# A cross-attention kernel on eight cores: two query projections exchange their PSUM banks, and one product of the second output tile moves ahead of the last projection of the first

## Chip, cores and metric

The kernel runs on one Trainium2 chip as one program on 8 cores. Every core computes 256 of the 2,048 output rows by itself; the cores exchange nothing. The metric is the device time in microseconds (us) of the slowest core.

## The reference, cut to what matters

```python
def _gqa_forward(hidden_state, encoder_hidden_state, mask, Wq, bq, Wk, bk, Wv, bv, Wo, bo, gamma, beta):
    q = hidden_state @ Wq + bq              # (4, 512, 512)
    k = encoder_hidden_state @ Wk + bk      # (4, 64, 128)
    v = encoder_hidden_state @ Wv + bv
    ...
    scores = jnp.einsum('bkgld,bksd->bkgls', q, k) * scale      # 32 query heads, 8 key heads, head size 16
    scores = scores + mask[:, :, None, :, :]
    attn = jax.nn.softmax(scores, axis=-1)
    out = jnp.einsum('bkgls,bksd->bkgld', attn, v)
    out = out.transpose(0, 3, 1, 2, 4).reshape(b, l, H)
    x = out @ Wo + bo + hidden_state
    mu = jnp.mean(x, axis=-1, keepdims=True)
    var = jnp.var(x, axis=-1, keepdims=True)
    return (x - mu) * jax.lax.rsqrt(var + EPS) * gamma + beta
```

All inputs and the output are float32.

## The kernel before

A core has 256 tokens, in two tiles `t` of 128. The 32 query heads are taken in four groups `c` (0 to 3) of 8 heads, 128 rows each. Every engine runs a list of steps that is written out by hand, and semaphores join the lists; there is no scheduler. The steps of one group, with the engine that runs each:

- `queries(c)` (TensorE): four products into the bank `query_bank(c)` give the transposed queries. `copy_queries(c)` (ScalarE) adds the bias and copies them out; for groups 2 and 3 the copy is only the rounded part `q_hi`, and `low_queries(c)` (VectorE, line 581) computes the remainder `q_lo` from the same bank.
- `scores(c)`, for groups 2 and 3 `split_scores(c)` (TensorE, line 289: three products, the last with `q_lo`), then `peaks(c)` and `max_parts(c)` (VectorE, lines 522 to 534) for the row maxima, `shift(c)` (TensorE, line 301) to subtract them, and `exps(c)` (ScalarE, line 419).
- `outputs(c)` (TensorE, line 321): probabilities times values, with the sums of the softmax in an extra column. `invert_sums(c)` and `divide(c)` (VectorE, lines 546 and 551) normalise into `o_norm`.
- `turn_outputs(c)` (TensorE, line 336) transposes `o_norm`, for groups 0 to 2 into the bank `ps_w`. `o_high(c)` (ScalarE, line 445) copies the rounded part `o_hi` out, and `o_low(c)` (VectorE, line 556) the remainder `o_lo`. Group 3 goes tile by tile (`last_o_high`, line 450, and `last_o_low`, line 561).
- `project(c, t)` (TensorE) adds three products to the bank of tile `t`, `ps_y[:, t]`: `o_hi` with `wo_hi` (line 344), `o_hi` with `wo_lo` (line 345), `o_lo` with `wo_hi` (line 346). The bank is first filled by `place(t)` (ScalarE, line 441) with the residual rows plus `bo`, a sum that GpSimd makes (`res`, line 689).

After `project(3, t)` the tile is finished: `measure(t)` (VectorE, lines 632 and 634) takes mean and variance, GpSimd computes the reciprocal root (lines 696 and 698), `centre(t)` and `finish(t)` (VectorE, lines 638 and 647) scale, and SyncE stores. Between `measure(0)` and `centre(0)` VectorE runs `last_o_low(1)`, which `project(3, 1)` needs.

PSUM has eight banks here: four for the scores (`ps_s`), two for the output tiles (`ps_y`), one for values and outputs (`ps_o`), and `ps_w`, which holds in turn the queries of group 0, those of group 3, and the transposed outputs of groups 0 to 2. So `turn_outputs(0)` waits until `q_lo_ready` is 2, that is until VectorE has read the queries of group 3 out of `ps_w`. The order on TensorE around the change is:

```python
queries(3, range(1, NK)); outputs(1); turn_outputs(0); split_scores(3); shift(2)
turn_outputs(1); project(0, 0); outputs(2); shift(3); project(1, 0); turn_outputs(2)
outputs(3, tiles=(0,)); project(0, 1); project(2, 0); turn_outputs(3, (0,))
outputs(3, tiles=(1,)); project(3, 0); turn_outputs(3, (1,))
for c in range(1, NC): project(c, 1)
```

ScalarE's order over the same time is `copy_queries(3)`, `wo_high(2)` (line 454), `o_high(0)`, `place(0)`, `exps(2)`, `o_high(1)`, `place(1)`, `wo_high(3)`, `exps(3)`. VectorE's is `peaks(2)`, `max_parts(2)`, `low_queries(3)`, `invert_sums(1)`, `divide(1)`, `o_low(0)`, `peaks(3)`, `max_parts(3)`, `o_low(1)`, and so on. GpSimd adds the residual of both tiles once the maxima of group 2 are there (`between_maxima(2)`).

Of the kernel before, what the change touches and what calls it, by code (L numbers as in the profile page):

```python
# [14 lines left out]
P = 128  # L15
# [4 lines left out]
T = B * L // CORES  # L20
# [32 lines left out]
def cross_attention(nc, head, first, wq, wv, wo, x_n, vec, out):  # L53
    with ExitStack() as ctx:
# [131 lines left out]
            return ps_w[:, t * P:(t + 1) * P]  # L186

        def query_bank(c):
            return (ps_w[:], ps_y[:, 0, :], ps_y[:, 1, :], ps_w[:])[c]

        def rows_of(q):
            return slice(q * R, (q + 1) * R)
# [24 lines left out]
        def _(pe):  # L217
# [24 lines left out]
            def queries(c, ks=range(NK)):  # L242
                if c >= 2:
                    pe.wait_ge(wq_in[c - 2], 16)
                for k in ks:
                    if c == 0:
                        pe.wait_ge(first_in[k], 16)
                    ws = wq_sb[:, c - 2, k, :] if c >= 2 else first_sb[:, k, T + c * P:T + (c + 1) * P]
                    last = mm(query_bank(c)[:, 0:T], ws, first_sb[:, k, 0:T], start=k == 0 and c in (0, 3), stop=k == NK - 1, skip_group_check=True)  # L249
                    if k == NK - 1:  # L250
                        last.then_inc(q_done, 1)

# [51 lines left out]
            def outputs(c, quads=range(QPC), tiles=range(NT)):  # L304
                if c == 0:
                    pe.wait_ge(v_ready, 1)
                    pe.wait_ge(v_ones_ready, 1)
                elif c == 1:
                    pe.wait_ge(o_norm_done, NT)
                elif c == NC - 1:  # L310
                    pe.wait_ge(o_norm_done, NT * 2)
                for q in quads:

                    pe.wait_ge(exp_done, QPC * (c + 1) if c == NC - 2 else QPC * c + q + 1)
                    for t in tiles:
                        bank, at = output_place(c, t)
                        at += q * KPQ * VW
                        for half in range(2):
                            for j in range(2):
                                toks = slice(t * P + j * R, t * P + (j + 1) * R)  # L320
                                last = mm(bank[rows_of(j), at:at + KPQ * VW], probs[:, c, q, half, toks],  # L321
                                          v_blk[:, half, q].rearrange("p g v -> p (g v)"), start=half == 0, stop=half == 1,
                                          skip_group_check=True)
                        if q == QPC - 1:
                            last.then_inc(pv_done, 1)

            def turn_outputs(c, tiles=range(NT)):
                if c == 0:
                    pe.wait_ge(q_lo_ready, NC // 2)
                elif c < NC - 1:  # L330
                    pe.wait_ge(o_lo_done, NT * c)
                elif c == NC - 1:
                    pe.wait_ge(exp_done, QPC * NC)
                for t in tiles:
                    pe.wait_ge(o_norm_done, NT * c + t + 1)
                    nc.tensor.transpose(turned_place(c, t), o_norm[:, c, t, :], identity).then_inc(o_t_done, 1)  # L336

            def project(c, t):
                pe.wait_ge(wo_lo_ready, c + 1)
                if c == 0:  # L340
                    pe.wait_ge(placed, t + 1)
                pe.wait_ge(o_lo_done, NT * c + (t + 1 if c == NC - 1 else NT))
                oh, ol = (o[:, c, t * P:(t + 1) * P] for o in (o_hi, o_lo))
                mm(ps_y[:, t, :], oh, wo_hi[:, c, :], start=False, stop=False, skip_group_check=True)  # L344
                mm(ps_y[:, t, :], oh, wo_lo[:, c, :], start=False, stop=False, skip_group_check=True)  # L345
                last = mm(ps_y[:, t, :], ol, wo_hi[:, c, :], start=False, stop=c == NC - 1, skip_group_check=True)  # L346
                if c == NC - 1:
                    last.then_inc(y_done, 1)
# [50 lines left out]
            project(2, 0)  # L399
            turn_outputs(3, (0,))  # L400
            outputs(3, tiles=(1,))
            project(3, 0)
            turn_outputs(3, (1,))
            for c in range(1, NC):
                project(c, 1)

        @block.scalar
        def _(act):
            go = nc.scalar.activation

            def copy_queries(c):
                act.wait_ge(q_done, c + 1)
                out = q_sb[:, c, :] if c < NC // 2 else q_hi[:, c - NC // 2, :]
                go(out, query_bank(c)[:, 0:T], ACT.Identity, bias=early_sb[:, E_BQ + c:E_BQ + c + 1]).then_inc(q_ready, 1)

            def exps(c):
                for q in range(QPC):
                    act.wait_ge(shifted, QPC * c + q + 1)
                    go(probs[:, c, q].rearrange("p h n -> p (h n)"), ps_s[:, c % 2, q, :], ACT.Exp).then_inc(exp_done, 1)  # L419

            def keep_mask():

                act.wait_ge(mask_spread, 2 * NT)
                go(mask_sb[:].rearrange("p (h t n) -> p t h n", h=2, t=NT), ps_s[:, :, :, 0:P], ACT.Copy).then_inc(mask_kept, 1)

            def place_mask(c, q):

                if c == 1:
                    act.wait_ge(s_opened, 2 * QPC)
                    act.wait_ge(mask_kept, 1)  # L430
                else:
                    act.wait_ge(exp_done, QPC * (c - 2) + q + 1)
                go(ps_s[:, c % 2, q, :], mask_sb[:], ACT.Copy).then_inc(mask_placed, 1)  # L433

            def place(t):

                act.wait_ge(q_ready, t + 2)
                if t == 1:
                    act.wait_ge(q_lo_ready, 1)
                act.wait_ge(res_ready, t + 1)  # L440
                go(ps_y[:, t, :], res[:, t, :], ACT.Copy).then_inc(placed, 1)

            def o_high(c):
                act.wait_ge(o_t_done, NT * (c + 1))
                go(o_hi[:, c, :], ps_w[:, 0:T], ACT.Copy).then_inc(o_hi_done, NT)  # L445

            def last_o_high(t):
                c = NC - 1
                act.wait_ge(o_t_done, NT * c + t + 1)
                go(o_hi[:, c, t * P:(t + 1) * P], turned_place(c, t), ACT.Copy).then_inc(o_hi_done, 1)  # L450

            def wo_high(c):
                act.wait_ge(wo_in[c * 2 // NC], 16)
                go(wo_hi[:, c, :], wo_raw[:, c, :], ACT.Copy).then_inc(wo_hi_ready, 1)  # L454


            act.wait_ge(zeroed, 2)
            go(warm[:, 1:2], warm[:, 0:1], ACT.Exp)
            act.wait_ge(head_in, 16)
            for q in range(QPC):  # L460
                go(neg_pick[:, q, :].rearrange("p (g s) -> p g s", g=KPQ),  # L461
                   early_sb[:, E_VHEAD:E_VHEAD + KPQ].rearrange("p (g s) -> p g s", s=1).broadcast_to([P, KPQ, HALF]),
                   ACT.Copy, scale=early_sb[:, E_NEG + q:E_NEG + q + 1]).then_inc(neg_pick_ready, 1)

            keep_mask()
            act.wait_ge(mask_kept, 1)
            go(ps_s[:, 0, 0, :], mask_sb[:], ACT.Copy).then_inc(first_mask_placed[0], 1)
            place_mask(1, 0)
            place_mask(1, 1)
            copy_queries(0)  # L470
            copy_queries(1)
            act.wait_ge(vt_done, 1)
            go(vt_rep[:].rearrange("p h (g s) -> p h g s", g=KPQ),
               ps_o[:, 0:S].rearrange("p (h o s) -> p h o s", h=2, o=1).broadcast_to([P, 2, KPQ, HALF]),
               ACT.Identity, bias=early_sb[:, E_BV:E_BV + 1]).then_inc(vt_repeated, 1)
            exps(0)
            wo_high(0)
            copy_queries(2)
            for q in range(QPC):
                place_mask(2, q)  # L480
            wo_high(1)
            exps(1)
            for q in range(QPC):
                place_mask(3, q)
            copy_queries(3)
            wo_high(2)
            o_high(0)
            act.wait_ge(y_opened, NT)
            place(0)
            exps(2)  # L490
            o_high(1)
            place(1)
            wo_high(3)
            exps(3)
            o_high(2)
            for t in range(NT):
                last_o_high(t)


            act.wait_ge(centred_done, 1)  # L500
            act.wait_ge(rstd_done, 1)
            go(scaled[:], centred[:, 0, 0:D // 2], ACT.Copy, scale=rstd[:, 0:1]).then_inc(scaled_done, 1)
# [257 lines left out]
```

## Time and profile before

| what | value |
|---|---|
| median of 3 runs | 44.41 us (42.19 to 45.27) |
| profiled execution, its own time | 42.04 us |
| span of its slowest core (core 1) | 40.2 us |
| spans of the 8 cores | 39.5 to 40.2 us |
| busy, of the span: TensorE products | 32.4 us (81%) |
| busy: VectorE, ScalarE, GpSimd | 21.3, 18.4, 10.7 us (53%, 46%, 27%) |

The span runs from the first to the last instruction of a core; the time of an execution also holds what lies around it, here 42.04 - 40.2 = 1.84 us. All times of the trace count from the start of the span of the core that is named, core 1 where none is. A product is counted as busy from its start to its modelled end, and products overlap, so TensorE's busy share says little; the starts and the waits say more. In the rows PE is TensorE (PEld its weight load), DVE VectorE, ACT ScalarE, POOL GpSimd.

### The profile page before, as it was taken

To read this page: it belongs to the slowest core of one execution; us is meant where nothing else is said; L and a number is where in the kernel's file an instruction comes from. 1 tells how busy PE (TensorE), PEld (TensorE's weight loads), DVE (VectorE), ACT (ScalarE), POOL (GpSimd) and SP (SyncE) were. 2 spreads that over 40 slices of the span, in tenths; PEclk is the share of its full clock that TensorE was granted. 3 is DMA by queue.
4 is the path that set the end of the run, shared out by engine and by line. 5 is a ranking of instruction groups with operands and counts; after the bars stand their busy time and mean duration, and the time that the engine had idled before them with its cause. 6 is when DMAs were issued, how large, how long until landed. Compare 5 with 4: busy or idle time off the path is not lost.

```text
span 40.2 us, 760 instructions; the slowest of 8 cores (39.5 to 40.2 us)
## 1 busy us (share of the span) xinstructions
PE 32.4 (81%) x276; PEld 22.2 (55%) x276; DVE 21.3 (53%) x57; ACT 18.4 (46%) x37; POOL 10.7 (27%) x21
## 2 busy tenths in 40 slices
PE   1999679889899999999999699999999899700000
PEld 1333078385469858695786586495786676200000
DVE  0000026390008899857188959997080739897600
ACT  2920060991402607789995639997801120400000
POOL 4100020000000000065750399119930003486000
PEclk9999999999999999999999999999999999999855
DMA  0069969999899589999300000000000000003360
GB/s 0 0 162 298 326 159 257 294 298 249 206 208 145 159 320 406 422 332 373 126 0 0 0 0 0 0 0 0 16 0 8 0 0 0 0 0 122 139 241 20
DMA packets 2163, 5.31 MB, mean 132 GB/s; under 512 B 240, under 2 KB 496, under 8 KB 2160
## 3 DMA queue, kind: packets, MB, share of 16 engines
q1 hardware_dynamic: 2160, 5.27, 44.1%
q8 instruction: 2, 0.03, 0.3%
q14 instruction: 1, 0.01, 0.1%
HBM read 4.74 MB, written 0.52 MB: 131 GB/s over the span
## 4 chain that ended last, share of the span: by engine, by line
PE 51%; DMA 16%; DVE 14%; issue 3%; POOL 2%; SPq 2%; POOLq 1%; DVEq 1%; ACT 1%
DMA first_sb<-first 16%; PE ps_y L249 8%; PE ps_w L249 6%; PE ps_s L272 5%; PE ps_s L301 5%; PE ps_s L289 5%; PE ps_o L321 4%; PE ps_y L344 4%; DVE stats L632 3%; DVE half_max L522 3%; PE ps_y L346 3%; PE ps_y L345 3%; PE ps_s L321 3%; DVE y L647 2%; PE ps_w L336 2%
## 5 line engine op out<-in xcount | busy, mean ns | idle before, releaser
L665 POOL TENSOR_TENSOR wo_lo<-wo_raw,wo_hi 128x512 fp32r<-128x512 f32 x4 | 5.1, 1281 | 14.2 <-DVE max_rows L534 13.6
L522 DVE TRANSPOSE_TENSOR_REDUCE half_max<-ps_s 128x16 f32<-128x512 f32 x8 | 5.3, 695 | 4.2 <-PE ps_s L272 3.2
L419 ACT ACTIVATE probs<-ps_s 128x512 f32<-128x512 f32 x8 | 4.3, 593 | 1.5 <-PE ps_s L301 1.5
L344 PE MATMUL ps_y<-wo_hi,o_hi 128*128 128x512 f32 x8 | 3.7, 462 | 0.2 <-DVE o_lo L561 0.2
L433 ACT ACTIVATE ps_s<-mask_sb 128x512 f32<-128x512 f32 x6 | 3.3, 592 | 0.0
L345 PE MATMUL ps_y<-wo_lo,o_hi 128*128 128x512 f32 x8 | 3.2, 395 | 0.0
L346 PE MATMUL ps_y<-wo_hi,o_lo 128*128 128x512 f32 x8 | 3.2, 395 | 0.0
L689 POOL TENSOR_TENSOR res<-res,vec_sb 128x512 f32<-128x512 f32 x2 | 2.5, 1280 | 2.1 <-ACT wo_hi L454 2.1
L321 PEld LDWEIGHTS ps_o<-v_blk,probs 128*64 128x64 f32 x80 | 2.6, 137 | 0.8 <-issue 0.8
L321 PE MATMUL ps_o<-v_blk,probs 128*64 128x68 f32 x80 | 3.0, 226 | 0.0
L592 DVE COPY mask_pick<-early_sb 128x128 f32<-128x128 f32 x1 | 0.2, 229 | 5.3 <-DMA early_sb<-head 5.3
L249 PE MATMUL ps_w<-first_sb 128*128 128x256 f32 x8 | 2.6, 418 | 0.3 <-DMA first_sb<-first 0.3
L351 PE MATMUL ps_s<-zeros 128*128 128x512 bf16 x4 | 1.9, 628 | 0.9 <-POOL zeros L671 0.9
L454 ACT ACTIVATE wo_hi<-wo_raw 128x512 fp32r<-128x512 f32 x4 | 2.5, 627 | 0.0
L301 PE MATMUL ps_s<-max_rows,neg_pick 128*128 128x512 bf16 x8 | 2.5, 392 | 0.0
L249 PE MATMUL ps_y<-first_sb 128*128 128x256 f32 x8 | 2.5, 392 | 0.0
L272 PE MATMUL ps_s<-q_sb,k_blk 64*128 64x256 f32 x16 | 2.3, 400 | 0.2 <-issue 0.2
L249 PE MATMUL ps_w<-first_sb,wq_sb 128*128 128x256 f32 x8 | 2.2, 392 | 0.0
L450 ACT ACTIVATE o_hi<-ps_s 128x128 fp32r<-128x128 f32 x2 | 0.6, 279 | 3.4 <-PE ps_s L336 3.4
L461 ACT ACTIVATE neg_pick<-early_sb 128x128 bf16<-128x128 f32 x2 | 0.7, 394 | 3.0 <-DMA early_sb<-head 3.0
L556 DVE TENSOR_TENSOR o_lo<-ps_w,o_hi 128x256 fp32r<-128x256 f32 x3 | 1.2, 411 | 1.5 <-ACT o_hi L445 1.5
L344 PEld LDWEIGHTS ps_y<-wo_hi,o_hi 128*128 128x128 f32 x8 | 1.5, 187 | 1.0 <-issue 0.7
(79 smaller groups left out, 59.2 us busy)
## 6 DMA issues: line engine op xcount, KB each, us to landing
first_sb<-first SPq DMA_DIRECT2D x4, 256.0 KB, 6.6
wo_raw<-wo SPq DMA_DIRECT2D x2, 512.0 KB, 11.4
vec_sb<-vec SPq DMA_DIRECT2D x1, 768.0 KB, 13.0
wq_sb<-wq SPq DMA_DIRECT2D x2, 256.0 KB, 9.6
res<-x_n SPq DMA_DIRECT2D x1, 512.0 KB, 13.5
early_sb<-head SPq DMA_DIRECT2D x1, 472.0 KB, 4.5
wv_id_sb<-wv SPq DMA_DIRECT2D x1, 320.0 KB, 7.4
out<-y SPq DMA_DIRECT2D x1, 256.0 KB, 2.1
```

Of the source, the lines that this page charges most:

```text
L249: last = mm(query_bank(c)[:, 0:T], ws, first_sb[:, k, 0:T], start=k == 0 and c in (0, 3), stop=k == NK - 1, skip_group_check=True)
L272: last = mm(ps_s[:, c % 2, q, half * T:(half + 1) * T], k_blk[rows_of(q), half, :], q_sb[rows_of(q), c, :], start=False, stop=True, skip_g ...
L301: mm(ps_s[:, c % 2, q, :].rearrange("p (h n) -> p h n", h=2), neg_pick[:, q, :], rows, start=False, stop=True, skip_group_check=True).then ...
L321: last = mm(bank[rows_of(j), at:at + KPQ * VW], probs[:, c, q, half, toks], v_blk[:, half, q].rearrange("p g v -> p (g v)"), start=half == ...
L344: mm(ps_y[:, t, :], oh, wo_hi[:, c, :], start=False, stop=False, skip_group_check=True)
L345: mm(ps_y[:, t, :], oh, wo_lo[:, c, :], start=False, stop=False, skip_group_check=True)
L346: last = mm(ps_y[:, t, :], ol, wo_hi[:, c, :], start=False, stop=c == NC - 1, skip_group_check=True)
L419: go(probs[:, c, q].rearrange("p h n -> p (h n)"), ps_s[:, c % 2, q, :], ACT.Exp).then_inc(exp_done, 1)
L433: go(ps_s[:, c % 2, q, :], mask_sb[:], ACT.Copy).then_inc(mask_placed, 1)
L454: go(wo_hi[:, c, :], wo_raw[:, c, :], ACT.Copy).then_inc(wo_hi_ready, 1)
L522: v.tensor_reduce(half_max[:, q], ps_s[:, c % 2, q, :].rearrange("p (h n r) -> p h n r", h=2, r=BLK), AX.X, ALU.max, apply_transpose=True) ...
L665: gp.tensor_tensor(wo_lo[:, c, :], wo_raw[:, c, :], wo_hi[:, c, :].bitcast(F32), ALU.subtract).then_inc(wo_lo_ready, 1)
```

## The change

It has two parts.

1. `query_bank`: the queries of group 2 go into `ps_w` and those of group 3 into `ps_y[:, 1]`, the other way round than before. With it go the flag that opens the bank (`start`, now for groups 0 and 2), the wait of `turn_outputs(0)` (`q_lo_ready` 1 in place of 2, that is for the remainder of group 2 alone), and the waits of `place(1)` (for the queries and the remainder of group 3 in place of group 2).
2. `project` is split: `project_high(c, t)` is its first product. The one of group 1 and tile 1 stands between `outputs(3, tiles=(1,))` and `project(3, 0)`, and `project(1, 1)` later runs only its other two.

```diff
         def query_bank(c):
-            return (ps_w[:], ps_y[:, 0, :], ps_y[:, 1, :], ps_w[:])[c]
+            return (ps_w[:], ps_y[:, 0, :], ps_w[:], ps_y[:, 1, :])[c]
...
-                    last = mm(query_bank(c)[:, 0:T], ws, first_sb[:, k, 0:T], start=k == 0 and c in (0, 3), stop=k == NK - 1, skip_group_check=True)
+                    last = mm(query_bank(c)[:, 0:T], ws, first_sb[:, k, 0:T], start=k == 0 and c in (0, 2), stop=k == NK - 1, skip_group_check=True)
...
             def turn_outputs(c, tiles=range(NT)):
                 if c == 0:
-                    pe.wait_ge(q_lo_ready, NC // 2)
+                    pe.wait_ge(q_lo_ready, 1)
...
-            def project(c, t):
+            def project_high(c, t):
+                oh = o_hi[:, c, t * P:(t + 1) * P]
+                mm(ps_y[:, t, :], oh, wo_hi[:, c, :], start=False, stop=False, skip_group_check=True)
+
+            def project(c, t, high=True):
...
-                mm(ps_y[:, t, :], oh, wo_hi[:, c, :], start=False, stop=False, skip_group_check=True)
+                if high:
+                    project_high(c, t)
...
             outputs(3, tiles=(1,))
+            project_high(1, 1)
             project(3, 0)
             turn_outputs(3, (1,))
-            for c in range(1, NC):
+            project(1, 1, high=False)
+            for c in range(2, NC):
                 project(c, 1)
...
-                act.wait_ge(q_ready, t + 2)
+                act.wait_ge(q_ready, 2 * t + 2)
                 if t == 1:
-                    act.wait_ge(q_lo_ready, 1)
+                    act.wait_ge(q_lo_ready, 2)
```

Lines after the first edit of `project` shift: the three products of `project` are lines 340, 350 and 351 of the changed kernel (344, 345 and 346 before).

On TensorE, from the last products of the values (L239) to the scores of group 2 (L289), the destination of the query products (L249) changes and their places do not:

```order
 L239 MATMUL ps_o<-wv_id_sb,vt_rep 128x128 x2
 L301 MATMUL ps_s<-max_rows,neg_pick 128x512 x2
-L249 MATMUL ps_y<-first_sb,wq_sb 128x256 x4
+L249 MATMUL ps_w<-first_sb,wq_sb 128x256 x4
 L321 MATMUL ps_o<-v_blk,probs 64x68 x16
 L301 MATMUL ps_s<-max_rows,neg_pick 128x512 x2
-L249 MATMUL ps_w<-first_sb,wq_sb 128x256
+L249 MATMUL ps_y<-first_sb,wq_sb 128x256
 L289 MATMUL ps_s<-q_hi,k_hi 128x256 x4
```

The four products of group 2 (the first pair of marked rows) now write `ps_w`, and the first of group 3 (the second pair) writes `ps_y`.

On TensorE near the end, from the transpose of group 3, tile 0 (L336) over `outputs(3, tiles=(1,))` (L321) to the end of `project(1, 1)`, before the change:

```order
L336 MATMUL ps_s<-wv_id_sb,o_norm 128x128
L321 MATMUL ps_s<-v_blk,probs 64x68 x8
L344 MATMUL ps_y<-wo_hi,o_hi 128x512
L345 MATMUL ps_y<-wo_lo,o_hi 128x512
L346 MATMUL ps_y<-wo_hi,o_lo 128x512
L336 MATMUL ps_s<-wv_id_sb,o_norm 128x128
L344 MATMUL ps_y<-wo_hi,o_hi 128x512
L345 MATMUL ps_y<-wo_lo,o_hi 128x512
L346 MATMUL ps_y<-wo_hi,o_lo 128x512
```

and the same place after it:

```order
L336 MATMUL ps_s<-wv_id_sb,o_norm 128x128
L321 MATMUL ps_s<-v_blk,probs 64x68 x8
L340 MATMUL ps_y<-wo_hi,o_hi 128x512 x2
L350 MATMUL ps_y<-wo_lo,o_hi 128x512
L351 MATMUL ps_y<-wo_hi,o_lo 128x512
L336 MATMUL ps_s<-wv_id_sb,o_norm 128x128
L350 MATMUL ps_y<-wo_lo,o_hi 128x512
L351 MATMUL ps_y<-wo_hi,o_lo 128x512
```

The first of the two L340 is the product of group 1 and tile 1; it left the group of three behind the second transpose and stands in front of `project(3, 0)`.

## Rows read from the trace of the kernel before

**Rows 1.** Span and granted TensorE clock of each core
```profile
core 1: 40.2 us, clock 0.972
core 2: 40.1 us, clock 0.994
```

**Rows 2.** Chain that ended last: start us, length us, what
```profile
22.66 0.38 DVE q_lo L581
...
31.27 0.30 DVE o_lo L561
```

**Rows 3.** Timeline, 21.5 to 26 us: start, length, engine, line, [idle before <-releaser]
```profile
21.60 1.17 PE L321 MATMUL ps_o<-v_blk,probs 128*64 128x68 f32 x32
23.09 0.44 PE L336 MATMUL ps_w<-wv_id_sb,o_norm 128*128 128x128 f32 x2 [0.32 <-DVE q_lo L581]
24.11 0.42 DVE L556 TENSOR_TENSOR o_lo<-ps_w,o_hi 128x256 fp32r<-128x256 f32 x1 [0.39 <-ACT o_hi L445]
24.13 0.60 ACT L441 ACTIVATE ps_y<-res 128x512 f32<-128x512 f32 x1
24.36 0.63 PE L301 MATMUL ps_s<-max_rows,neg_pick 128*128 128x512 bf16 x2
24.80 1.09 ACT L419 ACTIVATE probs<-ps_s 128x512 f32<-128x512 f32 x2
25.94 1.17 PE L321 MATMUL ps_s<-v_blk,probs 128*64 128x68 f32 x32
```

**Rows 4.** Timeline, GpSimd at 22.8 us
```profile
22.75 1.27 POOL L689 TENSOR_TENSOR res<-res,vec_sb 128x512 f32<-128x512 f32 x1 [2.13 <-ACT wo_hi L454]
```

**Rows 5.** Timeline of core 2, 22.7 to 25.9 us
```profile
22.78 2.52 POOL L689 TENSOR_TENSOR res<-res,vec_sb 128x512 f32<-128x512 f32 x2 [2.64 <-DMA res<-x_n]
23.88 0.63 PE L301 MATMUL ps_s<-max_rows,neg_pick 128*128 128x512 bf16 x2
24.18 0.60 ACT L441 ACTIVATE ps_y<-res 128x512 f32<-128x512 f32 x1 [0.65 <-POOL res L689]
24.71 1.07 ACT L419 ACTIVATE probs<-ps_s 128x512 f32<-128x512 f32 x2
25.83 0.20 PEld L321 LDWEIGHTS ps_s<-v_blk,probs 128*64 128x64 f32 x4 [0.46 <-ACT probs L419]
```

**Rows 6.** Timeline of TensorE, 28.6 to 29.5 and 30.8 to 32.7 us
```profile
28.52 0.69 PE L321 MATMUL ps_o<-v_blk,probs 128*64 128x68 f32 x16
29.14 0.50 PE L344 MATMUL ps_y<-wo_hi,o_hi 128*128 128x512 f32 x1
29.48 0.40 PE L345 MATMUL ps_y<-wo_lo,o_hi 128*128 128x512 f32 x1
29.72 0.39 PE L346 MATMUL ps_y<-wo_hi,o_lo 128*128 128x512 f32 x1
...
30.85 0.69 PE L321 MATMUL ps_s<-v_blk,probs 128*64 128x68 f32 x16
31.70 0.47 PE L344 MATMUL ps_y<-wo_hi,o_hi 128*128 128x512 f32 x1 [0.16 <-DVE o_lo L561]
32.01 0.40 PE L345 MATMUL ps_y<-wo_lo,o_hi 128*128 128x512 f32 x1
```

**Rows 7.** Timeline from 32.7 us, VectorE and TensorE
```profile
32.74 0.70 DVE L632 BATCH_NORM_STATS2 stats<-ps_y 128x6 f32<-128x512 f32 x1 [0.62 <-PE ps_y L346]
33.58 0.26 DVE L561 TENSOR_TENSOR o_lo<-ps_s,o_hi 128x128 fp32r<-128x128 f32 x1
33.95 0.19 PEld L344 LDWEIGHTS ps_y<-wo_hi,o_hi 128*128 128x128 f32 x1 [0.24 <-issue]
34.52 0.40 PE L346 MATMUL ps_y<-wo_hi,o_lo 128*128 128x512 f32 x1
34.66 0.48 DVE L647 SCALAR_TENSOR_TENSOR y<-centred,rstd,vec_sb 128x256 f32<-128x256 f32 x1 [0.17 <-POOL rstd L698]
35.06 0.69 DVE L632 BATCH_NORM_STATS2 stats<-ps_y 128x6 f32<-128x512 f32 x1
```

## Prediction, made before the changed kernel ran

> **What bounds the kernel now.** I read the spans of the cores first [rows 1]: core 1 is the slowest with 40.2 us, core 2 ends 0.1 us before it. Then the chain that ended last [rows 2], which near the two edits goes through VectorE's `low_queries(3)` (22.66 us) and through VectorE's remainder of the turned outputs of group 3, tile 0 (31.27 us). Then the timeline at these two places [rows 3, 4, 6, 7], and the same stretch on core 2 [rows 5].
>
> The reader is to see an engine that hardly ever rests. TensorE shows two short gaps in the stretch that the change touches. The first: `outputs(1)` ends at 21.60 + 1.17 = 22.77 us, and the transposes (L336) start at 23.09, 0.32 us later, held by `q_lo` [rows 3]. The second: the output products of tile 1 end at 30.85 + 0.69 = 31.54 us and `project(3, 0)` starts at 31.70, 0.16 us later, held by `o_lo` [rows 6]. The change takes the wait of the first and puts a product in the second.
>
> The chain names an engine's own order where no other release is recorded, and at 25.94 us it is worth looking behind it. `outputs(2)` starts there, and the exponentials of group 2 end at 24.80 + 1.09 = 25.89 [rows 3]. So this step of TensorE hangs on ScalarE, and ScalarE's list before it holds `place(0)`, which waits for GpSimd's residual sum: that ends at 22.75 + 1.27 = 24.02 [rows 4], and `place(0)` starts at 24.13 [rows 3].
>
> **Part 1, the exchanged banks.** No instruction is added or removed; eight products and their readers change their bank. Every one keeps its shape, and I take their durations as unchanged: 0.
>
> What goes is the hold of the transposes. At another place where output products hand over to the next form, the follower starts 0.62 us after a set of 16 that is busy for 0.69 us, that is 0.07 us before the modelled end (28.52, 29.14) [rows 6]. So the transposes come at 22.77 - 0.07 = 22.70 instead of 23.09: 0.39 us earlier. Bounds of what is worth at the end: 0.39, and 0.
>
> What is late next, step by step. `split_scores(3)` needs the remainder of group 3, ready at 22.66 + 0.38 = 23.04 [rows 2], only in its last four products, so it follows the transposes: 0.39 earlier. `o_low(0)` starts at 24.11 after an idle 0.39 [rows 3], so VectorE was free at 23.72; it gains all 0.39 but no more. `shift(2)` (24.36) gains 0.39 too. ScalarE does not: `o_high(0)` ends earlier, but `place(0)` stays at 24.13, since the sum of GpSimd that it waits for stands behind nothing that moves. Queued behind `place(0)` are `exps(2)`, then `o_high(1)`, `place(1)`, `wo_high(3)`, `exps(3)`; for the exponentials TensorE's `outputs(2)` waits.
>
> How early can `exps(2)` then start? Core 2 already shows the case. There the residual arrives late by its transfer, `place(0)` waits openly for GpSimd and starts at 24.18, the products of `shift(2)` are finished at 23.88 + 0.63 = 24.51, and the first exponential starts at 24.71: 0.53 us behind the start of `place(0)` [rows 5]. `outputs(2)` follows at 25.83, 1.65 us behind `place(0)`. With core 1's `place(0)` at 24.13 that gives 24.66 and 25.78, against 24.80 and 25.94 before [rows 3]. Of the 0.39 us, 0.16 pass and 0.23 turn into a wait for `place(0)`.
>
> From 25.78 the order is as before and TensorE, VectorE and ScalarE hand over to each other as they did; VectorE's maxima of group 3 are earlier by more than that. I carry the whole 0.16 to the second place. On core 2 the gain is 0, because `place(0)` bound there before.
>
> **Part 2, the product put forward.** One 128x512 product moves; the count stays. It needs only `o_hi` of group 1, and sits where TensorE rested for 0.16 us. Shifted by part 1, the 16 output products start at 30.85 - 0.16 = 30.69, so the product starts at 30.69 + 0.62 = 31.31. After such output products a first projection keeps the next one away for 29.48 - 29.14 = 0.34 us [rows 6]. `project(3, 0)` can then start at 31.65; by its `o_lo` alone it would start at 31.70 - 0.16 = 31.54. That is 0.11 late. But its own first product took 32.01 - 31.70 = 0.31 us to the second [rows 6], and behind a product of the same kind I take 0.24 for it, as from the second to the third at 29.48 and 29.72 [rows 6]. The second product of `project(3, 0)` comes at 31.89 instead of 31.85: 0.04 us late, and so does `y_done` of tile 0. Nearest rows from both sides: 0 if the product fits the gap, up to its busy time, 0.47 to 0.50 [rows 6], less the gap, which is 0.50 - 0.16 = 0.34. I take 0.04, the value by the starts, since products overlap and their busy time is not what they keep the next one away.
>
> The other side gives nothing back. Tile 1 has one product less behind the transpose, some 0.24 us. But `project(3, 1)` waits for VectorE: `last_o_low(1)` ends at 33.58 + 0.26 = 33.84, the load behind it starts at 33.95 after an idle 0.24 [rows 7]. That instruction stands behind `measure(0)`, which `project(3, 0)` releases. The 0.24 us only lengthen that idle time. And even `y_done` of tile 1, at 34.52 + 0.40 = 34.92, is earlier than VectorE wants it: `measure(1)` starts at 35.06, right behind `finish(0)` of 34.66 [rows 7]. So the end follows `project(3, 0)`, not the last product.
>
> For the inserted product the Trainium skill has another price (TensorE: Matmul & The Clock Gate, Back-to-back issue gap): a warm 512-column product holds the next one off by N/2.4 + 2.5 ns, 0.216 us, where the rows above show 0.34 for the first after output products. By that figure `project(3, 0)` would start at 31.53, in time for its `o_lo`, and the 0.04 us would go; the sum would be 0.16 instead of 0.12 on core 1.
>
> **Sum.** Core 1: 0.16 - 0.04 = 0.12 us earlier, span 40.08. Core 2: 0 - 0.04, span 40.14, now the slowest. So the slowest core gains 40.2 - 40.1 = 0.1 us: the execution of 42.04 becomes 41.94, 0.24% less. The profiled execution lies 2.37 us below the median of the runs shown, 44.41, and 0.15 below the fastest of them, 42.19. The predicted time is on the scale of that median: 44.41 x 41.94 / 42.04 = 44.3 us.
>
> **The rivals.**
>
> A, all of the hold passes (0.39 less 0.04): the execution takes 42.04 - 0.35 = 41.69. It needs exponentials that start with the earlier `shift(2)`. For it: on core 1 they started at 24.80, as the first shift product ended, not as `place(0)` allowed. Against it: GpSimd's end at 24.02 does not move [rows 4], and core 2 shows the wait [rows 5].
>
> B, slower: the inserted product delays the end. It stands in TensorE's list ahead of `project(3, 0)`, on which `measure(0)`, the reciprocal root, `finish(0)` and `measure(1)` hang one after the other. If it holds the array for its 0.50 us of busy time, `y_done` of tile 0 is 0.34 late. It decides as soon as part 1 gives less than 0.34: with 0.16 the execution takes 42.04 + 0.18 = 42.22, with 0, where the residual comes late, 42.38. For it: the gap of 0.16 us is shorter than any step between two projections [rows 6]. Against it: these steps are 0.24 to 0.34, not 0.50.
>
> C, no change: the transfer of the residual is late on the slowest core, as on core 2, so that part 1 gives 0 there and part 2 costs 0.04: 42.08. For it: core 2 lies only 0.1 us under the slowest [rows 1]. Against it: only one core of eight shows the transfer as the release.
>
> D, the end hangs on tile 1's products, and part 2 gains its 0.24 besides 0.16: 42.04 - 0.40 = 41.64. [rows 7] speak against it twice, as told.
>
> **How the numbers follow.** Forecast 0.52, A 0.08, B 0.15, C 0.20, D 0.05. All of these lie between 41.64 and 42.38, from 1.0% below to 0.8% above the profiled execution; a measurement of this kernel can tell about 2% from no change, 0.84 us. So within 2% gets 0.89. I leave 0.06 for faster and 0.05 for slower, for what none of these cases holds: each would need some 0.8 us, twice the largest single wait here. The likeliest case's own range, 0.16 below to 0.04 above the profiled execution, is 44.2 to 44.5 us at the median's scale. The range given is wider, because three runs of one program already lie between 42.19 and 45.27 and a new median may fall anywhere in that spread: it goes from the best case of the profiled execution, 41.7, to 45.2, just short of the slowest run shown.
>
> **What would show it.** Right: the transposes of group 0 start under 0.1 us after `outputs(1)` with no wait for `q_lo`; `place(0)` now waits openly for GpSimd on most cores; `outputs(2)` starts 1.65 us behind `place(0)`; `project(3, 0)` starts within 0.4 us of the inserted product; the idle time before `project(3, 1)` grows to 0.4 or more; spans of 40.0 to 40.2. Wrong: `exps(2)` start less than 0.5 us behind `place(0)`, or the `measure(0)` of a core moves by more than 0.3 us against its `outputs(1)`, or query products into the other bank take another time.

## Result, and the profile after

The changed kernel measured 3% slower: the ratio to the kernel before is 1.029, interval [1.024, 1.034]. It rests on two executions of each kernel, 43.33 and 43.31 us against 42.19 and 42.24 (the other two of the changed kernel, and two of the kernel before, were left out as disturbed). The median over all four executions is 43.97 us (43.31 to 45.40), against 43.33 (42.19 to 45.27) for the kernel before.

The spans of the profiled execution, 43.33 us, show where to look first:

```profile
core 1: 39.8 us, clock 0.978
core 2: 40.7 us, clock 0.971
core 3: 39.0 us, clock 0.983
core 6: 41.5 us, clock 0.991
```

One core of eight, core 6, sets the time; core 2 follows with 40.7, and the other six stand between 39.0 and 39.9 us, a little under the cores of [rows 1]. Core 6 in this execution and core 5 in the other (43.31 us) are both at 41.5. So two questions have to be kept apart: what the edits did to the stretch they touch, and what made one core late.

**The edited stretch.** The timeline of the changed kernel, core 1, at the exchanged banks (the counterpart of [rows 3, 4]):

```profile
21.25 1.17 PE L321 MATMUL ps_o<-v_blk,probs 128*64 128x68 f32 x32
22.35 0.44 PE L336 MATMUL ps_w<-wv_id_sb,o_norm 128*128 128x128 f32 x2
22.40 2.52 POOL L696 TENSOR_TENSOR res<-res,vec_sb 128x512 f32<-128x512 f32 x2 [2.13 <-ACT wo_hi L461]
23.63 0.63 PE L301 MATMUL ps_s<-max_rows,neg_pick 128*128 128x512 bf16 x2
23.81 0.60 ACT L448 ACTIVATE ps_y<-res 128x512 f32<-128x512 f32 x1 [0.54 <-POOL res L696]
24.34 1.07 ACT L426 ACTIVATE probs<-ps_s 128x512 f32<-128x512 f32 x2
25.46 1.17 PE L321 MATMUL ps_s<-v_blk,probs 128*64 128x68 f32 x32
```

The reader is to see that the wait for `q_lo` is gone: the transposes (L336) start 1.10 us behind `outputs(1)` (21.25), where they started 1.49 behind it, 0.39 earlier. `place(0)` (L448) now waits openly for GpSimd's sum, 0.54 us, and `outputs(2)` follows 25.46 - 23.81 = 1.65 us behind it, as forecast. From `outputs(1)` to `outputs(2)` it is 4.21 us where it was 4.34: 0.13 us less, 0.03 short of the forecast 0.16, because `place(0)` itself starts 2.56 us behind `outputs(1)` where it started 2.53 behind it.

The second place, TensorE, its weight loads and VectorE on the same core (the counterpart of [rows 6, 7]):

```profile
30.37 0.69 PE L321 MATMUL ps_s<-v_blk,probs 128*64 128x68 f32 x16
31.00 0.73 PE L340 MATMUL ps_y<-wo_hi,o_hi 128*128 128x512 f32 x2
31.57 0.39 PE L350 MATMUL ps_y<-wo_lo,o_hi 128*128 128x512 f32 x1
...
32.30 0.70 DVE L639 BATCH_NORM_STATS2 stats<-ps_y 128x6 f32<-128x512 f32 x1 [0.65 <-PE ps_y L351]
...
33.50 0.19 PEld L340 LDWEIGHTS ps_y<-wo_hi,o_hi 128*128 128x128 f32 x1 [0.47 <-issue]
```

The inserted product and the first of `project(3, 0)` stand in one row (L340, twice), without a wait. The load ahead of `project(3, 1)` now rests 0.47 us where it rested 0.24 [rows 7]: the 0.23 us that left the end of TensorE's list became idle time.

A measure that needs no clean start is the stretch from the start of `outputs(1)` to the first statistics of tile 0. Before: 32.74 - 21.60 = 11.14 us on core 1 [rows 3, 7], and 11.10 to 11.14 on seven of the eight cores. After: 32.30 - 21.25 = 11.05 on core 1, 11.01 to 11.05 on five of eight, core 6 among them (34.12 - 23.11 = 11.01). On the remaining three (11.12, 11.23 and 12.10) GpSimd's sum waited for the transfer of the residual; on core 2, the one with 12.10, until 23.31, and that core's span is 40.7. Its stretch was 11.51 before, so it moved by 0.59 us, one of the signs of being wrong that the prediction names. But how many cores the transfer holds up differs between executions of one kernel: three of eight in this trace of the changed kernel, none in its second (after_again, below). So the stretch that was edited became 0.1 us shorter where the residual came in time, and core 6 is late without it.

**The late core.** TensorE begins with ten products of zeros, which both kernels have: six, and then `WARM_UP` = 4 more into `ps_o`. Behind them come the products of the keys (L224) and of the queries (L249). These first products on core 6, the slowest:

```profile
3.43 1.92 PE L356 MATMUL ps_o<-zeros 128*128 128x512 bf16 x4
5.37 1.97 PE L224 MATMUL ps_o<-early_sb 128*128 128x64 f32 x8
8.01 1.22 PE L249 MATMUL ps_w<-first_sb 128*128 128x256 f32 x2
9.02 1.06 PE L249 MATMUL ps_y<-first_sb 128*128 128x256 f32 x2
9.88 0.71 PE L249 MATMUL ps_w<-first_sb 128*128 128x256 f32 x2
...
12.49 0.45 PE L272 MATMUL ps_s<-q_sb,k_blk 64*128 64x256 f32 x1 [0.18 <-issue]
```

and the same products on core 1:

```profile
3.42 1.26 PE L356 MATMUL ps_o<-zeros 128*128 128x512 bf16 x4
5.30 1.10 PE L224 MATMUL ps_o<-early_sb 128*128 128x64 f32 x8 [0.62 <-DMA early_sb<-head]
6.77 0.70 PE L249 MATMUL ps_w<-first_sb 128*128 128x256 f32 x2
7.30 0.59 PE L249 MATMUL ps_y<-first_sb 128*128 128x256 f32 x2
7.75 0.70 PE L249 MATMUL ps_w<-first_sb 128*128 128x256 f32 x2
...
10.63 0.49 PE L272 MATMUL ps_s<-q_sb,k_blk 64*128 64x256 f32 x2 [0.18 <-issue]
```

The two cores start the key products 0.07 us apart, and reach the scores of group 0 (L272) 1.86 us apart. Up to 9.9 us a pair of 256-column products moves the next one off by about 1.0 and 0.86 us on core 6 where it is 0.53 and 0.45 on core 1: about half speed, which I read as the lower of the clock's two levels, 1.2 in place of 2.4 GHz. The granted clock that the trace lists there does not show it (last section); that it is the clock rests on the durations of three kinds of products, zeros, keys and queries. On core 1 the speed rose during the last four zero products (1.26 us in place of 1.92). On core 6 it rose only with the third pair of query products (9.88), and from there on the durations are equal. Nothing in this part of the program was edited. The span of core 6 adds up from four pieces: 12.49 to the scores of group 0, 10.62 from there to `outputs(1)`, 11.01 for the edited stretch, 7.38 from the first statistics to the end. On core 1 they are 10.63, 10.62, 11.05 and 7.50: only the first is much longer on core 6. What the first theory then says: the 3% are not the change's, a core now and then keeps the lower clock level in its first microseconds, in either kernel. The rival: the change brings it about.

### The profile page after: what moved, and what is told of

It reads as the page before. It is cut to its first block, busy times and chain, and to the rows that moved or that the text cites. A ratio compares the mean times of both kernels' runs of the same rounds, so it can differ in the third digit from the quotient of the medians.

```text
span 41.5 us, 760 instructions; the slowest of 8 cores (39.0 to 41.5 us)
## 1 busy us (share of the span) xinstructions
PE 35.1 (84%) x276; PEld 24.3 (58%) x276; DVE 21.4 (51%) x57; ACT 18.3 (44%) x37; POOL 10.7 (26%) x21
## 4 chain that ended last, share of the span: by engine, by line
PE 79%; DVE 6%; POOL 3%; issue 2%; POOLq 1%; DVEq 1%
PE ps_y L249 10%; PE ps_w L249 10%; PE ps_o L321 7%; PE ps_s L272 5%; PE ps_s L301 5%; PE ps_y L340 5%; PE ps_o L224 5%; PE ps_s L356 5%; PE ps_s L289 4%; PE ps_s L321 4%; PE ps_o L356 4%; DVE stats L639 3%; PE ps_y L351 3%; PE ps_y L350 3%; DVE y L654 2%
## 5 line engine op out<-in xcount | busy, mean ns | idle before, releaser
L340 PE MATMUL ps_y<-wo_hi,o_hi 128*128 128x512 f32 x8 | 3.5, 463 | 0.1
L321 PEld LDWEIGHTS ps_o<-v_blk,probs 128*64 128x64 f32 x80 | 2.6, 137 | 0.8 <-issue 0.8
L321 PE MATMUL ps_o<-v_blk,probs 128*64 128x68 f32 x80 | 3.0, 226 | 0.0
L249 PE MATMUL ps_w<-first_sb 128*128 128x256 f32 x8 | 3.0, 478 | 0.0
L249 PE MATMUL ps_y<-first_sb 128*128 128x256 f32 x8 | 3.0, 456 | 0.0
L272 PE MATMUL ps_s<-q_sb,k_blk 64*128 64x256 f32 x16 | 2.3, 400 | 0.2 <-issue 0.2
L224 PEld LDWEIGHTS ps_o<-early_sb 128*128 128x128 f32 x8 | 1.8, 328 | 0.9 <-DMA early_sb<-head 0.9
L249 PEld LDWEIGHTS ps_w<-first_sb 128*128 128x128 f32 x8 | 1.9, 253 | 0.5 <-issue 0.2
L249 PE MATMUL ps_y<-first_sb,wq_sb 128*128 128x256 f32 x8 | 2.2, 392 | 0.0
L340 PEld LDWEIGHTS ps_y<-wo_hi,o_hi 128*128 128x128 f32 x8 | 1.5, 187 | 1.1 <-issue 0.7
L249 PEld LDWEIGHTS ps_y<-first_sb 128*128 128x128 f32 x8 | 1.7, 226 | 0.6 <-issue 0.3
```

What stands on the lines that cost most here:

```text
L224: last = mm(ps_o[:, 0:S], ctx_wk_sb[:, k, S:S + P], ctx_wk_sb[:, k, 0:S], start=k == 0, stop=k == NK - 1)
L272: last = mm(ps_s[:, c % 2, q, half * T:(half + 1) * T], k_blk[rows_of(q), half, :], q_sb[rows_of(q), c, :], start=False, stop=True, skip_g ...
```

## Experiments

Twelve kernels ran, in three sets; those of a set ran on the same chip with the kernel before. "Late" is a core with a span over 41 us at a mean granted clock of 0.935 or more; long cores at a lower clock are not counted. "Zero products" is `WARM_UP`, the last of them; six more stand ahead of it in every kernel. "Stretch" is that from `outputs(1)` to the first statistics, on the cores whose residual came in time (res_early: on all).

| kernel | zero products | executions | median us | late cores | stretch us |
|---|---|---|---|---|---|
| before, beside the three sets | 4 | 11, 24, 35 | 43.80, 44.34, 42.59 | 49 of 560 | |
| before_again | 4 | 6 | 44.46 | 5 of 48 | 11.11 to 11.14 |
| the changed kernel, first comparison | 4 | 4 | 43.97 | 2 of 32 | 11.01 to 11.05 |
| after_again | 4 | 6 | 42.12 | 2 of 48 | 11.01 to 11.05 |
| part1_only | 4 | 6 | 45.00 | 4 of 48 | 10.99 to 11.01 |
| part2_only | 4 | 6 | 42.17 | 2 of 48 | 11.15 to 11.18 |
| res_early | 4 | 4 | 44.98 | 2 of 32 | 11.6 to 12.7 |
| two_ahead | 4 | 1 | 42.33 | 0 of 8 | 11.25 to 11.28 |
| warm6, after_w6 | 6 | 12, 13 | 42.13, 42.08 | 0 of 200 | 11.02 to 11.05 (one core 10.93) |
| before_w6 | 6 | 12 | 42.32 | 0 of 96 | 11.11 to 11.13 |
| part1_w6 | 6 | 13 | 42.16 | 0 of 104 | 10.98 to 11.01 |
| part2_w6 | 6 | 12 | 42.26 | 0 of 96 | 11.15 to 11.19 |
| warm8 | 8 | 12 | 42.49 | 0 of 96 | 11.02 to 11.05 |

The count leaves out single cores between 41.5 and 42.7 us at a mean granted clock of 0.918 to 0.926. There are 3 among the 608 cores of the kernel before with four zero products, and one each in the first comparison of the changed kernel (core 5 of the second execution), in part1_only, res_early and part1_w6. No trace has one, so their cause stays open; six zero products do not exclude them.

What the traces say of all kernels at once: from the start of the scores of group 0 to `outputs(1)` it is 10.61 to 10.66 us on 111 of the 112 cores traced (10.78 on one), and from the first statistics to the end of a core 7.36 to 7.55, on average 7.43 to 7.46 in every one of the 14 traces. So the kernels differ in the edited stretch, and in the zero products at the start. Executions differ by when the scores of group 0 start (9.83 to 11.62 us, later on a late core) and by the residual.

**after_again**: the changed kernel, no edit. 

> The changed kernel once more, unaltered. Theory A (the edited stretch is 0.1 us shorter, and the 41.5 us of one core came from its first products running at the lower clock level, which falls on a core by chance): most executions have all eight spans between 39.0 and 40.3 us, time 41.8 to 42.2, ratio to before 0.99 to 1.01; where a core has a span of 41.3 or more, its start of the scores of group 0 is 1.5 us late and its stretch from outputs(1) to the first statistics is still 11.0 us. Theory B (the change itself costs it): again about 43.3 us in every execution, ratio 1.02 to 1.04, one core at 41.5 in each.

Measured: median 42.12 us in six executions, ratio to before 0.995 [0.983, 1.008]. The 3% did not come back. In two of the six a core was late, one of them in the profiled execution (span 43.4, start of the scores of group 0 at 14.35 us, stretch 11.02). Theory A held, B fell.

**before_again**: the kernel before, no edit. 

> The kernel before against itself. Theory A: ratio 1.00, and here too an execution now and then has a single core whose span is 1.2 to 2 us above the others, with the same late start. Theory B: no execution has such a core, all spans between 39.4 and 40.3.

Measured: ratio 0.992 [0.979, 1.005], and 5 late cores of 48. The profiled execution of this unedited kernel has one, core 1 with 43.4 us:

```profile
core 0: 39.7 us, clock 0.995
core 1: 43.4 us, clock 0.969
core 2: 40.2 us, clock 0.976
```

Its first products:

```profile
5.57 1.97 PE L224 MATMUL ps_o<-early_sb 128*128 128x64 f32 x8 [0.23 <-DMA early_sb<-head]
8.21 1.22 PE L249 MATMUL ps_w<-first_sb 128*128 128x256 f32 x2
9.23 1.06 PE L249 MATMUL ps_y<-first_sb 128*128 128x256 f32 x2
10.08 1.06 PE L249 MATMUL ps_w<-first_sb 128*128 128x256 f32 x2
10.93 1.06 PE L249 MATMUL ps_y<-first_sb 128*128 128x256 f32 x2
11.79 1.81 PE L249 MATMUL ps_w<-first_sb 128*128 128x256 f32 x4
13.43 0.60 PE L249 MATMUL ps_y<-first_sb 128*128 128x256 f32 x2
```

The same picture as on core 6 of the changed kernel, some 3 us longer: the lower level holds until about 13 us. So the kernel before has late cores as well, by more than the 2 us that theory A had expected, and theory B falls a second time. That they come about as often in both can be said only roughly: 54 of 608 cores and 4 of 80.

**part1_only**: the exchange of the banks without the product put forward.

```diff
             outputs(3, tiles=(1,))
-            project_high(1, 1)
             project(3, 0)
             turn_outputs(3, (1,))
-            project(1, 1, high=False)
-            for c in range(2, NC):
+            for c in range(1, NC):
                 project(c, 1)
```

> Only the exchanged banks. Theory A: outputs(1) to the first statistics 0.15 us shorter than before (10.98 to 11.0 in place of 11.13) where GpSimd's sum is on time, outputs(2) 1.65 us behind place(0), ratio 0.995 to 1.0. Theory B with the cost in part 1: about 43.3 us, ratio 1.03.

The stretch is 10.99 to 11.01 us on all eight cores, 0.13 shorter than before. On core 1:

```profile
21.60 1.17 PE L321 MATMUL ps_o<-v_blk,probs 128*64 128x68 f32 x32
...
32.59 0.70 DVE L637 BATCH_NORM_STATS2 stats<-ps_y 128x6 f32<-128x512 f32 x1 [0.62 <-PE ps_y L351]
```

Its median of 45.0 us says nothing on part 1: only one of the six executions has all its cores under 41 us, and that one took 42.09. The profiled execution shows a second way into a late start, on core 4 (41.6 us):

```profile
6.01 1.10 PE L224 MATMUL ps_o<-early_sb 128*128 128x64 f32 x8 [1.26 <-DMA early_sb<-head]
7.49 1.22 PE L249 MATMUL ps_w<-first_sb 128*128 128x256 f32 x2
```

Here TensorE was already at the upper level (1.10 us for the key products, as on a clean core), had rested 1.26 us for the first load, and fell to the lower level behind the key products, by the durations.

**part2_only**: the product put forward without the exchange (the lines of part 1 set back to those before). 

> Only the product put forward. Theory A: outputs(1) to the first statistics 0.04 us longer than before (11.15 to 11.18), ratio 1.00. Theory B with the cost in part 2: about 43.3 us, ratio 1.03.

The stretch is 11.15 to 11.18 us, 0.03 longer; ratio 0.998 [0.990, 1.006]. So the two parts give -0.13 and +0.03, together the -0.10 of the changed kernel.

**two_ahead**: one more product in the gap.

```diff
             project_high(1, 1)
+            project_high(2, 1)
             project(3, 0)
             turn_outputs(3, (1,))
             project(1, 1, high=False)
-            for c in range(2, NC):
-                project(c, 1)
+            project(2, 1, high=False)
+            project(3, 1)
```

> The changed kernel with the products of groups 1 and 2 (tile 1) both ahead of the last projection of tile 0. If such a product costs its step once the gap is full, the second costs 0.23: outputs(1) to the first statistics 11.25 in place of 11.03 us, the first of the two still only 0.03. Rival (the products hide behind the wait for o_lo): 11.03.

Measured: 11.25 to 11.28 us, 0.23 longer than with one. The gap takes one product almost free of charge, and no second one; the three in a row are at 30.93 in its timeline:

```profile
30.31 0.69 PE L321 MATMUL ps_s<-v_blk,probs 128*64 128x68 f32 x16
30.93 0.96 PE L340 MATMUL ps_y<-wo_hi,o_hi 128*128 128x512 f32 x3
31.74 0.40 PE L350 MATMUL ps_y<-wo_lo,o_hi 128*128 128x512 f32 x1
```

**res_early**: GpSimd's sum no longer waits for the maxima of group 2.

```diff
-            between_maxima(2)
             pool.wait_ge(res_in, 16)
```

> The changed kernel with GpSimd's residual sum freed of its wait for the maxima of group 2. If place(0) waiting for that sum is what kept 0.25 of the 0.39 us, place(0) now follows o_high(0) and outputs(2) starts 3.95 us behind outputs(1) in place of 4.21, and outputs(1) to the first statistics falls from 11.03 to 10.8 us. Rival: GpSimd's sum, now beside VectorE's maxima of group 2, slows these, the maxima end later by 0.2 us or more, and the stretch does not shrink.

`place(0)` did follow `o_high(0)`, but the rival won: the stretch grew to 11.6 to 12.7 us. GpSimd and VectorE on core 1:

```profile
20.79 2.50 POOL L695 TENSOR_TENSOR res<-res,vec_sb 128x512 f32<-128x512 f32 x2 [0.28 <-DMA res<-x_n]
...
21.68 0.41 DVE L537 TENSOR_TENSOR max_cols<-max_cols 128x16 f32<-128x16 f32 x1
22.12 1.20 DVE L539 TENSOR_TENSOR max_cols<-max_cols 128x16 f32<-128x16 f32 x1
```

Each of these two subtractions takes 0.18 us in the changed kernel (core 1, at 21.45 and 21.66). Here they end at 22.09 and 23.32, within 0.05 us of the ends of GpSimd's two sums (20.79 + 1.25 and 20.79 + 2.50). So by these times VectorE's subtractions did not end before GpSimd's sums did. The Trainium skill (SBUF — State Buffer, SBUF: two separate sides) says the same: a VectorE operation with two inputs in SBUF and a GpSimd operation that reads SBUF share a port pair that is locked for a whole instruction. The wait that keeps back 0.26 of the 0.39 us is there for a reason, and this way to the rest is closed. One of the two cores that the table counts as late here (core 4, 41.6 us) has no late start; its stretch is 12.69 us.

**warm6 and warm8**: if a late start comes from what TensorE does in its first microseconds, more zero products ahead of the keys should end it.

```diff
-WARM_UP = 4
+WARM_UP = 6
```

(8 in warm8.) 

> The changed kernel with six zero products in place of four at TensorE's start (all other work the same). Theory A2 (a core comes late when TensorE did too little in its first microseconds: it rested for the first load or ran the thin products of the keys, and its clock stayed at or fell to the lower level): cores with spans over 41 us at a normal mean clock become rarer than the 5 of 80 and 15 of 136 seen so far in the changed kernel and the one before; the other cores stay at 39.5 to 40.5. Rival (they come by chance, whatever TensorE does first): as many late cores as before, about 4 of 48.

> The changed kernel with eight zero products in place of four. Theory A2: no or nearly no core late; but the scores of group 0 start up to 0.8 us later where the extra products stand in front of the keys, spans 39.8 to 41.0. Rival: as many late cores as before, about 4 of 48.

No core of 96 was late in either, where the kernel before, on the same chip in turn with them, had 21 of 192. The medians are 42.13 (eleven of the twelve executions between 42.09 and 42.35) and 42.49, against 44.34 for the kernel before. Eight products cost more than six on the core that stays longest at the lower level, whose zero products end last (core 4, span 40.7):

```profile
3.43 3.51 PE L356 MATMUL ps_o<-zeros 128*128 128x512 bf16 x8
6.78 1.00 PE L224 MATMUL ps_o<-early_sb 128*128 128x64 f32 x8
```

The key products take 1.00 us here, the upper level, but start 1.5 us later than on the clean core above.

The traces show where a clean and a late start part. In the eight traces with four zero products, 64 cores, the speed had risen by the end of the key products on 60: these took 1.00 to 1.81 us. On the other four they took 1.97, and these are four of the five cores with a late start. The fifth is core 4 of part1_only, with a rest of 1.26 us ahead of the keys, the longest of the 64. With six zero products the keys take at most 1.40 on the 40 cores traced and the longest rest is 0.71, and no start is late.

**The four w6 kernels**: before, after, part 1 and part 2 alone, each with six zero products, on one chip. Their expectations, in this order: 

> The kernel before with six zero products in place of four at TensorE's start. If the late cores come from what TensorE does first and not from the change, this kernel has none either (0 to 1 of 48), and its time is that of a clean start: 42.2 us, 0.1 more than the changed kernel with the same start. Rival (the change itself made the starts clean or unclean): late cores as before, 4 or 5 of 48, median near 44.

> The changed kernel with six zero products, once more, beside the three others: 42.1 us, 0.05 to 0.15 under before_w6, that is what the edited stretch is shorter by, 0.1. Rival (a clean start hides a cost of the change elsewhere): at or above before_w6.

> Only the exchanged banks, with six zero products: 0.14 us under before_w6 and 0.03 under after_w6, since the product put forward costs 0.03. Rival (part 2 gains something at the end that the stretch to the first statistics does not show): at or above after_w6.

> Only the product put forward, with six zero products: 0.03 us above before_w6. Rival (it gains at the end of TensorE's work): below before_w6.

No core late in 400 by the count above (left out of it is core 5 in one execution of part1_w6, 42.4 us at 0.921). The kernel before is among them: its median falls from 42.59 (35 executions beside these) to 42.32. Taking only executions with no core above 41 us, the medians are: before 42.29 (10 executions), after 42.04 (9), part 1 42.16 (12), part 2 42.23 (10). The changed kernel is not slower. But neither signs nor sizes settle the parts: after against before is 0.25 us, more than the 0.10 of the stretch; part 1 alone came out 0.12 above both parts together, where 0.03 below was expected; and part 2 alone came out 0.06 below before_w6, where 0.03 above was expected. By the times both of the last two rivals would hold, that part 2 gains something at the end. The traces contradict them: the end of a core, behind the first statistics, is on average 7.44 us in the trace of before_w6, 7.45 in after_w6, 7.44 in part1_w6 and 7.46 in part2_w6. What does differ between executions is the residual and the start. In the profiled execution of before_w6 four of eight cores had their residual late by its transfer, in that of after_w6 none, but in that of warm6, the same kernel as after_w6, four again; in before_w6 a late residual lengthens the stretch by up to 0.7 us (11.86).

Nor are six zero products free: of the 35 executions of the kernel before beside these, the 20 with no core above 41 us have a median of 42.02, under the 42.29 of before_w6. With scatter of this size between executions a tenth stays below what the times can tell; the stretch can.

## Why the prediction was right and wrong

**Right: part 1.** The hold of 0.39 us went, `place(0)` moved by only 0.03 us against `outputs(1)`, `outputs(2)` came 1.65 us behind it, and of the forecast 0.16 us, 0.13 arrived (part1_only). Rival A fell with it. The step from core 2's rows to what all cores would show held.

**Right: part 2.** The forecast was 0.04 us late and nothing back at the end. Measured: 0.03, the idle time before the last projection grew from 0.24 to 0.47, and the end behind the first statistics is as long as before, so that rival D fell. By the 0.216 us of the Trainium skill (TensorE: Matmul & The Clock Gate, Back-to-back issue gap) that was weighed there it would have been nothing; the rows were nearer, though the second product in two_ahead costs 0.23. Rival B's delay, 0.34, is excluded by part2_only, where it is 0.03.

**Wrong: the sum, and the chances.** The step that failed is the one from the stretch to the slowest core. "Sum" took the spans of one execution [rows 1] and moved them by the edits, as if all in front of `outputs(1)` stood still. In that execution all eight cores happened to have a clean start. About one core in eleven of the kernel before has not (54 of 608), and with eight cores that is about every second execution (42 of 76): its time is then set by a core at 41.6 to 44.0 us, some 1.6 to 4 us late, 16 to 40 times the effect of the change. A late start is a term that the sum put at nothing, and on core 6 it measured 1.86 us. The text held the sign of it in hand, the spread of 42.19 to 45.27 for one program, and used it to widen the range; but in the chances it said that nothing in sight was worth 0.8 us, "twice the largest single wait here", and gave 0.05 to slower. The largest wait inside the edited stretch was the wrong yardstick for the difference of two small samples. That the median of all four executions, 43.97 us, lies near the predicted 44.3 is luck: the executions under each of the two medians lie 2 to 3 us apart, far more than the edit can move them. (A slip in "Sum": 40.2 - 40.14 is 0.06 us, not 0.1; it changes nothing here.)

**What the 3% was.** Shown: it does not come back with the same kernel (0.995), the edited stretch is 0.1 us shorter on the very core that made the time, and that core lost 1.86 us in its first 12 us, in code that is the same in both kernels. The second of the two executions, with core 5 at 41.5 us, has no trace; its mean granted clock, 0.919, is lower than that of the late cores counted here, so that its cause stays open. That the kernel before has such cores too (41.8, 41.9 and 42.2 us, in 3 of 76 executions) speaks against the change as its cause. Shown by the traces: a start is late where the speed has not risen by the end of the key products, or, on one core, where it fell behind them after a long rest; and two more zero products end that. Not shown: that the doubled durations are the clock, which rests on them alone, and what makes the rise come early on one core and late on another. Rival C, the late residual, was at work too, on core 2 (40.7 us), but did not set the time.

## What to carry to other kernels

When the executions of one unedited program differ by more than the edit can be worth, first find out what differs between them; here most of it lay in the first 12 us, and two more zero products took it away. That was worth 2.2 us of the median in one set (44.34 to 42.13, the edit included) and 0.3 in another (42.59 to 42.32), where the edit was worth 0.1. Compare an edit by a stretch of the trace that begins behind the noisy part, core by core, and trust a ratio of a few executions only where the core that sets the time shows the cause in the edited code. Before a wait on an idle engine is removed, look for what it keeps apart: here a sum of GpSimd and two subtractions of VectorE.

## What the runs showed of the hardware that was not expected

The granted clock that the tables list does not show the lower level at the start. Core 6 of the changed kernel, columns from the left: stretch, length, busy time (and instructions) of PE, PEld, DVE, ACT and POOL, PEclk, DMA share, GB/s:

```profile
5.00:7.00 2.00, 1.98 (x9) 1.64 (x8) 0.23 (x1) 0.69 (x2) 0.21 (x1) 1.00 0.83 193
7.00:9.00 2.00, 2.00 (x12) 1.50 (x12) 0.68 (x3) 0.75 (x2) 0.00 (x0) 1.00 1.04 315
```

PEclk is 1.00 where each product takes about twice its time, and the mean of this latest of the cores, 0.991, is the second highest of the eight. For the level of the clock at the start the durations of equal products are the better witness. The Trainium skill (TensorE: Matmul & The Clock Gate, What's actually happening) tells the lower level as the state at rest, which activity lifts; the durations agree for the start, with 9.9 us as the moment of the rise on core 6 and about 13 on core 1 of before_again, against a clean core whose key products (5.30 us) already run at the upper level. On core 4 of part1_only the speed had risen during the zero products, and after a rest of 1.26 us and the key products it fell back.
